# GpSimd issues the output's stores and the reloads of x in a graph-attention layer

## What was changed

SyncE's program no longer contains the 32 loads of a 128 x 256 tile of x (`xr`) and the 32 stores of an output tile (`o_sb`), 128 KB each. GpSimd's program contains them instead: in its round t, behind the addition, it issues the store of tile t-5 and the load of x for tile t-1. The first two loads of x come when `sigma` is ready. Both kinds keep their semaphores. SyncE still waits at the end for all stores.

```diff
--- before.py
+++ after.py
@@ -221,11 +221,6 @@
                     sp.wait_ge(flip_done, flips_to(t - NS))
                 sp.dma_start(e32[:, r, :].bitcast(i32), adj_v[t]).then_inc(adj_in[r], 16)
 
-            def load_x(t):
-                if t >= 2:
-                    sp.wait_ge(y_done, t - 1)
-                sp.dma_start(xr[:, t % 2, :], x_v[:, t, :]).then_inc(xr_in[t % 2], 16)
-
             def turn_hi(t):
                 r = t % NE
                 if t >= NE:
@@ -246,14 +241,8 @@
                         eT[:, 2 * r + 1, k * DC:k * DC + WIDE[t]].rearrange("p (b n) -> p b n", n=P),
                         lo_rows(t, k)[:, 0:WIDE[t]]).then_inc(tlo_in[r], 16)
 
-            def store(t):
-                sp.wait_ge(norm_done, t + 1)
-                sp.dma_start(out_v[t], o_sb[:, t % 2, :]).then_inc(stored[t % 2], 16)
-
             load(0)
             load(1)
-            load_x(0)
-            load_x(1)
             sp.wait_ge(xsq_dve_done, NG - SA)
             load(2)
             sp.wait_ge(dcol_done, NG)
@@ -263,13 +252,6 @@
                 turn_lo(t)
                 if t + NS < NT:
                     load(t + NS)
-                if t >= 5:
-                    store(t - 5)
-                if t >= 2 and t - 1 < NT:
-                    load_x(t - 1) if t - 1 >= 2 else None
-            load_x(NT - 1)
-            for t in range(NT - 5, NT):
-                store(t)
             for r in range(2):
                 sp.wait_ge(stored[r], 16 * (NT // 2))
 
@@ -299,6 +281,15 @@
                 pool.wait_ge(scaled_done, t + 1)
                 pool.wait_ge(xr_in[t % 2], 16 * (t // 2 + 1))
                 nc.gpsimd.tensor_tensor(y[:, r, :], y[:, r, :], xr[:, t % 2, :], ALU.add).then_inc(y_done, 1)
+
+            def load_x(t):
+                if t >= 2:
+                    pool.wait_ge(y_done, t - 1)
+                nc.gpsimd.dma_start(xr[:, t % 2, :], x_v[:, t, :]).then_inc(xr_in[t % 2], 16)
+
+            def store(t):
+                pool.wait_ge(norm_done, t + 1)
+                nc.gpsimd.dma_start(out_v[t], o_sb[:, t % 2, :]).then_inc(stored[t % 2], 16)
 
             def normalise(t):
                 r = t % NY
@@ -312,6 +303,8 @@
                                         ALU.subtract, ALU.mult).then_inc(norm_done, 1)
 
             pool.wait_ge(sigma_ready, 1)
+            load_x(0)
+            load_x(1)
             for t in range(NT):
                 if t >= 1:
                     inv_sum(t - 1)
@@ -319,12 +312,21 @@
                     normalise(t - 5)
                 if t >= 3:
                     add_x(t - 3)
+                if t >= 5:
+                    store(t - 5)
+                if t >= 3:
+                    load_x(t - 1)
             inv_sum(NT - 1)
             normalise(NT - 5)
+            store(NT - 5)
             for t in range(NT - 3, NT):
                 normalise(t - 1)
                 add_x(t)
+                store(t - 1)
+                if t == NT - 3:
+                    load_x(NT - 1)
             normalise(NT - 1)
+            store(NT - 1)
 
         @block.scalar
         def _(act):
```

## The program it belongs to

```python
h = x @ W.T
e = leaky_relu((h @ a1)[:, None] + (h @ a2)[None, :], negative_slope=0.2)
e = where(adj == 0, -9e15, e)
h_prime = softmax(e, axis=1) @ h
out = layernorm(x + h_prime, axis=-1)      # eps 1e-5, no scale, no shift
```

## The kernel as it stood

| | us |
|---|---|
| median of 3 runs | 465.05 (464.48 to 466.56) |
| profiled execution, its own time | 464.09 |
| profiled execution, span in the trace | 461.9 |

### One profiled run, no edit

How to read it: one execution, slowest core, us unless ns; L and a number is a source line. 1 busy time by engine, 2 the same in 40 slices (tenths; PEclk the granted TensorE clock), 3 DMA queues, 4 the chain that set the end, 5 groups by cost and what they waited for, 6 DMA issues and landing times.

```text
span 461.9 us, 9401 instructions
## 1 busy us (share of the span) xinstructions
PE 441.1 (95%) x3844; PEld 398.5 (86%) x3844; DVE 412.2 (89%) x420; ACT 399.4 (86%) x330; POOL 304.8 (66%) x169
## 2 busy tenths in 40 slices
PE   5986997999999999999999999999999999999994
PEld 4975886999999999998999999999999999999883
DVE  4975999999999999999999999999989999999401
ACT  2936879999999999999999999899989899999700
POOL 0000102227989999989999979888866777789425
PEclk9999899999999999999999999999999999999998
DMA  7991469999989999999999999999979999995971
GB/s 242 402 419 82 76 85 318 275 265 288 304 228 277 276 269 301 277 287 287 262 294 270 267 240 272 268 271 275 278 222 275 277 260 295 274 207 111 194 167 42
DMA packets 156458, 115.23 MB, mean 249 GB/s; under 512 B 139648, under 2 KB 152320, under 8 KB 152320
## 3 DMA queue, kind: packets, MB, share of 16 engines
q1 hardware_dynamic: 155728, 114.57, 94.6%
q10 hardware_dynamic: 688, 0.07, 0.1%
HBM read 75.83 MB, written 4.19 MB: 173 GB/s over the span
## 4 chain that ended last, share of the span: by engine, by line
PE 89%; DMA 4%; ACT 3%; DVE 2%; issue 1%; POOLq 0%; POOL 0%; ACTq 0%; DVEq 0%
PE ps L716 12%; PE ps L717 12%; PE ps L722 12%; PE ps L730 12%; PE ps L729 12%; PE ps L728 12%; PE ps L701 11%; PE ps L668 5%; DMA eT<-rows 2%; DMA a<-in_L_gnn_a_dram 1%; PE ps L641 1%; PE ps L654 1%; ACT e L384 1%; ACT rows L354 1%; DVE h_lo L579 1%
## 5 line engine op out<-in xcount | busy, mean ns | idle before, releaser
L311 POOL TENSOR_SCALAR o_sb<-y,mv,rstd 128x256 f32<-128x256 f32 x32 | 133.0, 4156 | 32.9 <-DMA out_dram<-o_sb 31.2
L728 PE MATMUL ps<-h_hi,eT 128*128 128x256 f16 x496 | 135.2, 273 | 0.0
L729 PE MATMUL ps<-h_lo,eT 128*128 128x256 f16 x496 | 135.2, 273 | 0.0
L730 PE MATMUL ps<-h_hi,eT 128*128 128x256 f16 x496 | 135.2, 273 | 0.0
L502 DVE CUSTOM_DVE_ANT_0 e<-mask,nd_row 128x4096 f32<-128x4096 bf16 x30 | 133.6, 4452 | 1.0
L306 POOL TENSOR_TENSOR rstd<-veps,powers 128x1 f32<-128x1 f32 x32 | 114.9, 3591 | 22.7 <-DVE veps L545 22.7
L716 PE MATMUL ps<-h_hi,eT 128*128 128x256 f16 x528 | 117.0, 273 | 2.4 <-DMA eT<-rows 2.4
L392 ACT ACTIVATE e<-e,ebias 128x4096 f32<-128x4096 f32 x32 | 119.0, 3719 | 0.2
L384 ACT ACTIVATE e<-e,s_col 128x4096 f32<-128x4096 f32 x32 | 118.8, 3713 | 0.0
L717 PE MATMUL ps<-h_lo,eT 128*128 128x256 f16 x528 | 117.0, 273 | 0.0
L525 DVE TENSOR_TENSOR rows<-e,rows 128x2048 f16<-128x2048 f32 (+1 forms) x33 | 71.3, 2162 | 7.3 <-ACT rows L405 7.3
(11 more groups left out here) (71 smaller groups left out, 438.1 us busy)
## 6 DMA issues: line engine op xcount, KB each, us to landing
e<-in_adj_dram SPq DMA_DIRECT2D x32, 2048.0 KB, 8.8
eT<-in_x_dram SPq DMA_DIRECT2D x8, 512.0 KB, 8.9
xr<-in_x_dram SPq DMA_DIRECT2D x32, 128.0 KB, 8.4
out_dram<-o_sb SPq DMA_DIRECT2D x32, 128.0 KB, 8.2
eT<-rows SPq DMA_TRANSPOSE x66, 5.2
w_sb<-in_L_gnn_W_dram SPq DMA_DIRECT2D x1, 256.0 KB, 3.5
ident<-in_identity_dram ACTq DMA_DIRECT2D x1, 64.0 KB, 6.5
eT<-nd_row SPq DMA_TRANSPOSE x4, 4.8
```

Source lines behind the costliest of these rows:

```text
L311: nc.gpsimd.tensor_scalar(o_sb[:, t % 2, :], y[:, r, :], mv[:, r, 0:1], rstd[:, r:r + 1], ALU.subtract, ALU.mult).then_inc(norm_done, 1)
L728: nc.tensor.matmul(sums, hiT[:, j, :], h_hi[:, j, :], start=False, stop=False)
L729: nc.tensor.matmul(sums, hiT[:, j, :], h_lo[:, j, :], start=False, stop=False)
L730: last = nc.tensor.matmul(sums, loT[:, j, :], h_hi[:, j, :], start=False, stop=(j == NT - 1))
```

## Measured

The edit cost 0.89% of the run time.

| | before | after |
|---|---|---|
| median | 464.76 us (464.10 to 466.56, 4 runs) | 469.06 us (468.24 to 470.92, 4 runs) |
| ratio to before | | 1.0089, 95% interval 1.0061 to 1.0117 |
| profiled execution, its own time | 464.09 us | 468.24 us |
| span in the trace | 461.9 us | 466.1 us |
| start of ScalarE's scaling of the last tile, right behind the last product | 455.60 us | 455.51 us |

A forecast was written before the change was run, and what follows sets the result against it. The prediction took TensorE to bound the kernel, with GpSimd's room in the rounds deciding the cost. It summed 465 us plus 2 for the end plus 1 to 2 for hold-ups to 468.5 us, range 464 to 492.

The forecast's parts named there:

- 2 us for the end of the program: At the end: GpSimd issues the last store behind a 1.23 us normalisation, estimated 1 to 2 us later; 2 in the sum.
- 1 to 2 us for hold-ups of GpSimd in the rounds: In GpSimd's rounds: two more instructions in a nearly full engine, held up by VectorE, add 1 to 2 us.
- TensorE as the bound, with nothing to gain from a shorter SyncE queue: Whole kernel: TensorE is busy 441.1 of 461.9 us, so relieving SyncE's queue can give back little.
- The 31.2 us in which GpSimd waited for stores, off the path: Before GpSimd's normalisation: 31.2 us of waiting lie off TensorE's path; nothing is taken from the sum for them.
- GpSimd nearly full, some 8 us a round held up by VectorE: In a steady round of about 12 us: VectorE holds up GpSimd's power and normalisation some 8 us, leaving little room.
- The price of an issue, 0.5 to 1 us: On GpSimd, two issues a round: 0.5 to 1 us each, against SyncE's 0.44 us for issuing a store.
- The allowance for more where VectorE holds an issue up: On GpSimd in the rounds: an issue may cost more than 0.5 to 1 us where VectorE holds it up; no size.
- the 480 us that a shortfall of 1 us a round was to give: Over 27 rounds: 1 us short each, less 12 us GpSimd may fall behind, gives 15 us, so 480 us.
- its way to "not slower": In the rounds: issues fall wholly into held-up time, transposes' queue eases slightly, 464 us; chance of within 0.5% 0.38.

## Review

### Why the time was in the range, and the sum behind it was not right

The forecast of 468.5 us was a sum: 465 us as before, 2 us for the end of the program and 1 to 2 us for hold-ups of GpSimd in the rounds. The main cause of the measured 4.3 us is GpSimd's drain at the end of the program. Without a DMA of its own GpSimd ended 0.1 us behind its last operation; after 64 DMAs of 128 KB the drain goes on for 5.3 us behind the last issue, until 465.9 us, while the last store had landed by 462.1 us. All engines meet at the end, so 3.6 us of it are added to the time. The other 0.6 us of the 4.2 us between the two spans are the last store, which landed 462.1 instead of 461.5 us into the run. That the drain is a cost of its own, and no wait for data, was shown by letting GpSimd wait until all stores had landed: the drain then still took 5.295 us, with no DMA packet moving, and the kernel 471.80 us.

- TensorE as the bound, with nothing to gain from a shorter SyncE queue: right. TensorE was busy for 441.2 us after, 441.1 before, and the last product ended at the same point within 0.1 us, although the stores and reloads landed 2 to 3 us sooner after their issue.
- The 31.2 us in which GpSimd waited for stores, off the path: right. They went to zero and nothing came of it.
- GpSimd nearly full, some 8 us a round held up by VectorE: right. Its four operations other than the addition took 8.8 us a round on average before (0.49 + 0.57 + 3.59 + 4.16) and 9.0 us after (3.02 + 3.67 + 0.79 + 1.50), where not held up they take 2.7 us (0.30 + 0.57 + 0.56 + 1.23). So on average some 6 us a round were held up, before and after; the 8 us are those of a steady round before.
- The price of an issue, 0.5 to 1 us: right, 0.62 and 0.57 us on average. The allowance for more where VectorE holds an issue up was not needed: the 32 stores took 608 to 626 ns each and the loads 552 to 727 ns. But that lay in where they fell, beside other VectorE operations than the mask; with 64 tiny loads added early, two issues ran beside a mask operation, and the next began 2.2 and 2.3 us after them instead of 0.53.
- 1 to 2 us for hold-ups in the rounds: wrong, nothing reached the end, and the 480 us that a shortfall of 1 us a round was to give stayed away too. The issues took the place of time in which GpSimd had been held up anyway; the round kept its 11.89 us and the hold-up moved from the power and the normalisation to the two operations on the softmax sum. That the issues fit into held-up time is what the prediction had as its way to "not slower", and this part of it was true.
- 2 us in the sum for the end, by an estimate of 1 to 2 us for a later last store: mis-sized, and for an incomplete reason. It was 4.2 us, of which the store is 0.6 us. The drain was not in the sum. The estimate came from the operations that the page lists, and the sequencers' instructions at the end of the program are not among them.

So 468.5 us was close to the 469.06 measured by luck: a term too many and a term too small nearly cancelled.

The page "SBUF — State Buffer" of the Trainium skill, in "SBUF: two separate sides", says that a DMA issued from GpSimd can wait for its descriptors while VectorE runs in a mode that takes both ports. The traces do not name VectorE's modes. With the 64 tiny loads added the trace agrees, if the mask operation is in such a mode: beside it the next issue came 1.7 us late. In the changed kernel no store or load in the rounds was issued beside it, and no issue is lengthened: at 251.5 us both stand beside VectorE's subtraction (251.52 to 253.81 us) and take 0.63 and 0.56 us. The landings, at 5.3 and 6.4 us, were sooner than in SyncE's queue.

Open: what GpSimd does in the drain, and what sets its length. 32 DMAs of 128 KB gave 2.7 us and 64 gave 5.3 us, but 64 further loads of 2 KB each, issued early, added nothing, which fits the bytes as well as a ceiling; large and small DMAs in other numbers would tell them apart. Open too: with the reloads of x alone on GpSimd's queue the median was 468.39 us, some 3 us more than the end of its profile accounts for.

### What to carry to other kernels

When a queue's work is moved to another engine, look at the end of the program as well: list each engine's last instructions, the sequencer's own included, and ask which one the others will wait for. Moving only the last stores back does not help against this cost; with the last two back on SyncE the kernel still took 468.04 us against 464.86 before. And an engine that the profile shows as full may be full of hold-ups: then small additions replace waiting rather than add to it.

### What was not expected of the hardware

GpSimd's drain at the end of the program lasted 5.3 us after 64 DMAs that it had issued, 2.7 us after 32 and 0.1 us after none; after 64 it was as long when all of them had landed before it began. And VectorE's mask operation held up GpSimd's issuing: 2.2 and 2.3 us from one tiny load to the next beside it, 0.53 us elsewhere.
